# A graph-attention kernel on one core: TensorE's order across two edge steps, and attention logits in two PSUM banks instead of one

## The chip, the core and the metric

The kernel runs on one core of a Trainium2 chip. The metric is the device time of one execution in microseconds (us), of which the median over runs is compared. A profile of one execution gives the duration and the start of each instruction on TensorE (PE; its weight loads are PEld), VectorE (DVE), ScalarE (ACT), GpSimd (POOL) and on the DMA queues.

## What is computed

Two layers of graph attention over 625 nodes with 768 features and 20,000 edges, each with a residual or a layer norm around it. Layer 0 has 8 heads, layer 1 has one. The core of the reference for one layer:

```
fs = (x @ Ws + bs).reshape(-1, H, D)
fd = (x @ Wd + bd).reshape(-1, H, D)
e = jax.nn.leaky_relu(fs[src] + fd[dst], 0.2)
logits = jnp.einsum('ehd,hd->eh', e, attn)
m = jax.ops.segment_max(logits, dst, num_segments=N)
ex = jnp.exp(logits - m[dst])
denom = jax.ops.segment_sum(ex, dst, num_segments=N)
alpha = ex / denom[dst]
out = jax.ops.segment_sum(alpha[:, :, None] * fs[src], dst, num_segments=N)
return jax.nn.elu(out)
```

## The kernel before

The edges stand in order of their destination and are cut into tiles of 128 edges, each with destinations in one window of 32 nodes. Four tiles (lanes) make a **step**; a layer has 44 steps (`S`), run as 11 trips of 4 (`RING`), the first trip written out and ten in a hardware loop on each engine. Around the steps of a layer stand the projections before it and the node work behind it; the change does not touch these.

No scheduler decides the order: each engine's program is written by hand, engines meet by semaphores, and each engine runs its own list in order. In one step, for the four lanes at once:

- **Gather (POOL, L566).** Four indirect DMAs fetch the rows `fs[src]` into one of four slots of `gring`. A slot is free again when the weighted sums of the step that used it last are done (`agg_mm`).
- **Rows (PE, `rows_turned`, L1251 and L1252).** For each of six feature chunks c: four pairs of a transpose of `gring` (128x128, fp32) and a bf16 matmul that adds `fd[dst]`, into PSUM bank 2 + c % 3.
- **Rectify (ACT, `rectify`, L619).** The chunk's ReLU from PSUM into one of three buffers `rz`.
- **Dots (PE, `dots`, L1261).** Four 32-column matmuls (the profile counts two passes each, hence x8) of `rz` with the attention vector, summed over the six chunks into the logits. The logits stand in PSUM bank 5. Between dots 0 and dots 1 `linear_part` (L1268, L1271) adds the linear share of the leaky ReLU.
- **Maxima (DVE, `maxima`, L972 to L979).** Two scans and a subtraction, once dots 5 is done.
- **Exponential (ACT, L623), turned back (PE, `turned_back`, L1277 and L1278), copy (ACT, `copy_xT`, L629).** The weights are exponentiated, transposed into PSUM bank 6 and copied to `xT`.
- **Sums of weights (PE, `sums_of_weights`, L1287).** Small matmuls into bank 7, read by `merge` and `merge_rows` on DVE (L997 to L1013 in layer 0).
- **Weighted sums (PE, `weighted`, L1298 in layer 0, L1303 in layer 1)** of the gathered rows, with one-hot weights that DVE makes (`weigh`, L988), into banks 0 and 1; `merge_rows` adds them on DVE (L1015 in layer 0, L1019 in layer 1).

DVE also prepares the next step (`prepare`, L950 to L953) between the maxima and `weigh`.

PE's program runs one step behind itself in part: in step k's `edges` (L1307) stand the rows and all six dots of step k, and, in between, the turning back, the sums and the weighted sums of step k - 1. The order before, with r for rows and d for dots of step k: r0, r1, turned back (k-1), r2, d0, linear, d1, sums (k-1), r3, d2, r4, d3, weighted (k-1), r5, d4, d5. The kernel's functions that the change touches:

Of the kernel before, what the change touches and what calls it, by code (L numbers as in the profile page):

```python
# [5 lines left out]
def gnn_kernel(nc, x, src, dst, W1s, b1s, W1d, b1d, attn1, ln1_w, ln1_b,  # L6
               Wos, bos, Wod, bod, attno, lno_w, lno_b, out):
    f32, bf16, i32 = mybir.dt.float32, mybir.dt.bfloat16, mybir.dt.int32
    ALU, ACT, AX = mybir.AluOpType, mybir.ActivationFunctionType, mybir.AxisListType
# [46 lines left out]
    with ctx:  # L56
# [302 lines left out]
        def split(v, H):  # L359
            return v.rearrange("p (h d) -> p h d", h=H)  # L360

        fs_final = lambda l, k: 16 * (len(range(k, NC, 2)) * (l + 1))
        fd_final = lambda l: 16 * PIECES * LANES * NC * (l + 1)

# [231 lines left out]
        def _(act):  # L596
# [19 lines left out]
            def rectify(k, c):  # L616
                act.wait_ge(zT_mm, k * KC + (c + 1))
                least(act, dot_mm, k * KC + (c + 1 - ZB))
                nc.scalar.activation(rz[:, c % ZB, :], ps[:, 2 + c % ZB, :], ACT.Relu).then_inc(relu_done, 1)  # L619
# [16 lines left out]
            def edges(l, k, u, first=False):  # L636

                prev, b = k - 1, (u - 1) % 2
                rectify(k, 0)
                if not first:  # L640
                    exponential(prev, b)
                rectify(k, 1)
                if not first:
                    copy_xT(prev, b)
                rectify(k, 2)
                rectify(k, 3)
                if not first:
                    correction(l, prev)
                rectify(k, 4)
                rectify(k, 5)  # L650

            sqrt_var(1, rstd[:, 0:1])
# [56 lines left out]
        def _(ve):  # L709
# [255 lines left out]
            def maxima(k, u):  # L965


                b = u % 2
                ve.wait_ge(dot_mm, k * KC + KC)
                ve.wait_ge(prep_ready, k + 1)  # L970
                least(ve, fwd_done, k)
                scan(fwd[:, b, :], brow[:, b, 0:P], ps[:, 5, 0:P], fwd[:, 1 - b, P - 1:P], ALU.add, ALU.max)\  # L972
                    .then_inc(fwd_done, 1)
                ve.wait_ge(fwd_done, k + 1)
                least(ve, xT_mm, k - 1)
                scan(seg[:, b, ::-1], brow[:, b, 1:P + 1][:, ::-1], fwd[:, b, ::-1], NEG, ALU.add, ALU.max)\
                    .then_inc(seg_done, 1)
                ve.wait_ge(seg_done, k + 1)
                tt(prob[:, b, :], ps[:, 5, 0:P], seg[:, b, :], ALU.subtract).then_inc(dlt_ready, 1)  # L979

            def weigh(l, k, u):
                b = u % 2
# [7 lines left out]
            def merge(l, k, s, u, stores):  # L990

                b, H = u % 2, heads[l]
                now, old = acc[:, b, :], acc[:, 1 - b, :]
                sw = swc[:, ds(s, 1)]
                ve.wait_ge(den_mm, k + 1)
                least(ve, state_stored[b], stores)
                ts(absent[:, 0:H], ps[:, 7, 0:H], 0.5, NEG, ALU.is_lt, ALU.mult).then_inc(small_step, 1)  # L997
                ve.wait_ge(small_step, 3 * k + 1)
                tt(mt[:, 0:H], ps[:, 7, H1:H1 + H], absent[:, 0:H], ALU.add).then_inc(small_step, 1)
                ve.wait_ge(small_step, 3 * k + 2)  # L1000
                stt(now[:, ROW:ROW + H], old[:, ROW:ROW + H], sw, mt[:, 0:H], ALU.add, ALU.max).then_inc(small_step, 1)
                ve.wait_ge(small_step, 3 * k + 3)
                stt(d1[:, 0:H], old[:, ROW:ROW + H], sw, now[:, ROW:ROW + H], ALU.add, ALU.subtract).then_inc(d1_ready, 1)

            def merge_rows(l, k, u):
                b, H = u % 2, heads[l]
                now, old = acc[:, b, :], acc[:, 1 - b, :]
                ve.wait_ge(c1_ready, k + 1)
                if l == 0:
                    tt(now[:, D:D + H], old[:, D:D + H], c1[:, 0:H], ALU.mult)  # L1010
                    tt(split(now[:, 0:D], H), split(old[:, 0:D], H), bc(c1[:, 0:H], 2, HD), ALU.mult).then_inc(scaled, 1)
                    ve.wait_ge(scaled, k + 1)
                    tt(now[:, D:D + H], now[:, D:D + H], ps[:, 7, 0:H], ALU.add).then_inc(den_read, 1)  # L1013
                    ve.wait_ge(agg_mm, k + 1)
                    tt(halves(now[:, 0:D]), halves(now[:, 0:D]), ps[:, 0:2, 0:HALF], ALU.add).then_inc(merged, 1)  # L1015
                else:
                    stt(now[:, D:D + 1], old[:, D:D + 1], c1[:, 0:1], ps[:, 7, 0:1], ALU.mult, ALU.add).then_inc(den_read, 1)
                    ve.wait_ge(agg_mm, k + 1)
                    stt(halves(now[:, 0:D]), halves(old[:, 0:D]), c1[:, 0:1], ps[:, 0:2, 0:HALF],  # L1019
                        ALU.mult, ALU.add).then_inc(merged, 1)  # L1020
# [131 lines left out]
        def _(te):  # L1152
# [100 lines left out]
                              start=False, stop=True, skip_group_check=True)  # L1253
                last.then_inc(zT_mm, 1)

            def dots(k, c):
                te.wait_ge(relu_done, k * KC + (c + 1))
                if c == 0:
                    least(te, dlt_ready, k)
                for j in range(LANES):  # L1260
                    last = mm(ps[j * WIN:(j + 1) * WIN, 5, 0:P], attn32[:, c, :], rz[:, c % ZB, j * P:(j + 1) * P],  # L1261
                              start=(c == 0), stop=(c == KC - 1), skip_group_check=True)
                last.then_inc(dot_mm, 1)

            def linear_part(l, u):
                b, H = u % 2, heads[l]
                for j in range(LANES):
                    mm(ps[j * WIN:j * WIN + H, 5, 0:P], gring[:, u, j, D:D + H], ident[:, :],  # L1268
                       start=False, stop=False, skip_group_check=True)
                for j in range(LANES):  # L1270
                    mm(ps[j * WIN:j * WIN + H, 5, 0:P], fdw[0:FDP, b, j, D:D + H], hotT[0:FDP, b, j * P:(j + 1) * P],  # L1271
                       start=False, stop=False, skip_group_check=True)

            def turned_back(k, b):
                te.wait_ge(prob_ready, k + 1)
                least(te, xT_copied, k)
                turn(ps[:, 6, 0:P], prob[:, b, :], ident[:, :])  # L1277
                turn(ps[:, 6, P:2 * P], seg[:, b, :], ident[:, :]).then_inc(xT_mm, 1)  # L1278

            def sums_of_weights(l, k, b):  # L1280
                H = heads[l]
                te.wait_ge(xT_copied, k + 1)
                te.wait_ge(hot_ready, k + 1)
                least(te, den_read, k)
                for at, of, x0 in ((0, hot, 0), (H1, hotF, P)):
                    for j in range(LANES):
                        last = mm(ps[j * WIN:(j + 1) * WIN, 7, at:at + H], of[:, b, j, :],  # L1287
                                  xT[:, b, x0 + j * WIN:x0 + j * WIN + H], start=True, stop=True, skip_group_check=True)
                last.then_inc(den_mm, 1)

# [14 lines left out]
                last.then_inc(agg_mm, 1)  # L1305

            def edges(l, s, u, trip, first=False):  # L1307
                k, prev, b = l * S + s, l * S + s - 1, (u - 1) % 2
                te.wait_ge(rows_in[u], 16 * LANES * (l * LOOPS + trip + 1))
                te.wait_ge(prep_ready, k + 1)  # L1310
                rows_turned(k, u, 0)
                rows_turned(k, u, 1)
                if not first:
                    turned_back(prev, b)
                rows_turned(k, u, 2)
                dots(k, 0)
                linear_part(l, u)
                dots(k, 1)
                if not first:
                    sums_of_weights(l, prev, b)  # L1320
                rows_turned(k, u, 3)
                dots(k, 2)
                rows_turned(k, u, 4)
                dots(k, 3)
                if not first:
                    weighted(l, prev, (u - 1) % RING)
                rows_turned(k, u, 5)
                dots(k, 4)
                dots(k, 5)

            for l in range(2):
                if l:
                    for c in range(NC):
                        transposes(1, c)
                        project(1, 2 * c)
                        project(1, 2 * c + 1)
                te.wait_ge(proj_read, 2 * NC * (l + 1))
                for u in range(RING):
                    edges(l, u, u, 0, u == 0)
                with te.Fori(1, LOOPS) as i:  # L1340
                    for u in range(RING):
                        edges(l, i * RING + u, u, i)
                k = (l + 1) * S - 1
                turned_back(k, 1)
                sums_of_weights(l, k, 1)
                weighted(l, k, RING - 1)
# [24 lines left out]
```

## Time and profile before

| what | value |
|---|---|
| median of 3 runs | 1310.81 us (1309.43 to 1311.14) |
| time of the profiled execution | 1308.78 us |
| span of that execution | 1307.0 us |
| busy PE / PEld / DVE / ACT / POOL | 76% / 54% / 62% / 35% / 30% of the span |
| 200 to 600 us (steps of layer 0) | PE 372.16 us busy of 400, granted clock 1.00 |
| 780 to 1200 us (steps of layer 1) | PE 388.66 us busy of 420, granted clock 0.99 |

The span is the time between the first and the last instruction that the profile shows; the 1.78 us between it and the execution's time lie around it. A granted clock of 1.00 is TensorE's full 2.4 GHz. Matmuls overlap in the array and their ends are modelled, so what one costs is best read from the distance between starts.

### The profile page before, as it was taken

The page shows a single profiled execution, that of the slowest core. Times are in us where ns is not written, and L with a number is a line of the kernel's source. Part 1 is how long each engine was busy: PE and PEld are TensorE (multiplying, and loading weights), DVE is VectorE, ACT ScalarE, POOL GpSimd, SP SyncE. Part 2 cuts the span into 40 slices and gives each one's busy share as a digit, 9 for nine tenths or more (in the row PEclk, how much of TensorE's full clock was granted, in tenths as well). Part 3 has the DMA queues.
Part 4 walks back from the last instruction along what each step waited for, and adds up shares of the span by engine and source line. Part 5 has one row for each costly group of instructions (what it writes and reads, how often), then busy time and mean ns, then how long its engine had stood idle before and what let it go on. Part 6 is the DMA issues. An engine that isn't in the chain of part 4 may idle for free.

```text
span 1307.0 us, 38742 instructions
## 1 busy us (share of the span) xinstructions
PE 988.0 (76%) x15340; PEld 699.7 (54%) x15340; DVE 810.0 (62%) x2159; ACT 454.8 (35%) x953; POOL 393.1 (30%) x425
## 2 busy tenths in 40 slices
PE   3799059999999999995287919999999999998000
PEld 2555047777777777773154516666666666665000
DVE  5476237777777777774688634555555555555484
ACT  2000024444444444442544004444444444444131
POOL 1100404344343343421310042443434434330330
PEclk9699579999999999997597959999999999999555
DMA  6316737767667677653421274677676766762640
GB/s 225 136 46 123 275 137 219 228 200 227 217 206 227 207 225 221 199 195 143 151 80 43 62 247 130 203 228 216 207 234 202 223 221 201 232 207 98 217 136 23
DMA packets 76357, 235.90 MB, mean 180 GB/s; under 512 B 19306, under 2 KB 32095, under 8 KB 76052
## 3 DMA queue, kind: packets, MB, share of 16 engines
q0 software_dynamic: 31520, 156.30, 40.2%
q1 hardware_dynamic: 44788, 78.98, 17.2%
q8 instruction: 27, 0.44, 0.1%
q14 instruction: 22, 0.18, 0.0%
HBM read 185.83 MB, written 43.44 MB: 175 GB/s over the span
## 4 chain that ended last, share of the span: by engine, by line
PE 61%; ACT 12%; DVE 9%; DMA 5%; issue 3%; SPq 3%; POOL 0%; ACTq 0%; DVEq 0%; POOLq 0%
PE ps L1251 20%; PE ps L1261 12%; PE ps L1252 8%; ACT work L619 7%; PE ps L1175 7%; PE ps L1298 5%; PE ps L1303 4%; DMA gring<-in_x_dram 2%; PE ps L1277 2%; ACT prob L623 2%; DMA work<-dloc_rows 2%; ACT work L686 2%; PE ps L1268 2%; SPq L428 1%; SPq L382 1%
## 5 line engine op out<-in xcount | busy, mean ns | idle before, releaser
L566 POOL DMA_INDIRECT gring<-fs_table,srcq x352 | 339.4, 964 | 686.2 <-PE ps L1298 227.9
L619 ACT ACTIVATE work<-ps 128x512 f32<-128x512 f32 x528 | 315.9, 598 | 574.5 <-PE ps L1252 574.2
L1251 PE MATMUL ps<-ident,gring 128*128 128x128 f32 x2112 | 434.0, 287 | 80.0 <-DVE work L953 75.0
L1251 PEld LDWEIGHTS ps<-ident,gring 128*128 128x128 f32 x2112 | 302.6, 143 | 173.2 <-issue 144.9
L1252 PE MATMUL ps<-work 96*128 96x128 bf16 x2112 | 391.4, 222 | 0.0
L1261 PE MATMUL ps<-work,attn 128*32 128x128 f32 x4224 | 223.6, 284 | 29.4 <-ACT work L619 29.4
L1252 PEld LDWEIGHTS ps<-work 96*128 96x128 bf16 x2112 | 235.3, 111 | 0.0
L1175 PE MATMUL ps<-wts,gring 128*128 128x384 f32 x480 | 171.4, 521 | 5.8 <-ACT gring L606 2.9
L950 DVE COPY work<-fd 96x776 bf16 x352 | 115.3, 386 | 85.0 <-PE ps L1252 58.6
L1261 PEld LDWEIGHTS ps<-work,attn 128*32 128x32 f32 x4224 | 86.4, 109 | 109.7 <-issue 56.2
L1175 PEld LDWEIGHTS ps<-wts,gring 128*128 128x128 f32 x480 | 97.4, 205 | 75.5 <-issue 20.5
L972 DVE TENSOR_TENSOR_SCAN fwd<-brow,fwd,ps 128x128 f32<-128x128 bf16 x88 | 42.2, 480 | 101.3 <-PE ps L1261 101.3
L1019 DVE SCALAR_TENSOR_TENSOR acc<-acc,small,ps 128x768 f32<-128x768 f32 x44 | 44.6, 1014 | 81.0 <-PE ps L1303 81.0
L571 POOL DMA_INDIRECT work<-states,pidx x40 | 43.4, 1085 | 128.4 <-DMA states<-acc 71.5
L988 DVE TENSOR_TENSOR work<-work,xT 128x1024 f32<-128x1024 f32 (+1 forms) x88 | 65.5, 745 | 7.2 <-ACT xT L629 7.2
L1298 PE MATMUL ps<-gring,work 128*32 128x96 f32 x2816 | 67.7, 249 | 0.9 <-DVE work L988 0.9
L1303 PE MATMUL ps<-gring,work 128*32 128x384 f32 x704 | 65.7, 491 | 0.0
L1298 PEld LDWEIGHTS ps<-gring,work 128*32 128x32 f32 x2816 | 62.6, 111 | 0.9 <-DVE work L988 0.9
L1162 PE MATMUL ps<-ident,gring 128*128 128x128 f32 x60 | 10.8, 330 | 62.7 <-DVE gring L1095 46.1
L1277 PE MATMUL ps<-ident,prob 128*128 128x128 f32 x88 | 28.9, 329 | 31.4 <-ACT prob L623 31.4
L1015 DVE TENSOR_TENSOR acc<-acc,ps 128x768 f32<-128x768 f32 x44 | 42.0, 954 | 13.0 <-PE ps L1298 12.8
L953 DVE TENSOR_SCALAR work<-work,consts 96x512 bf16<-96x512 bf16 x88 | 30.0, 340 | 29.1 <-DMA work<-dloc_rows 29.1
(202 smaller groups left out, 927.9 us busy)
## 6 DMA issues: line engine op xcount, KB each, us to landing
states<-acc SPq DMA_DIRECT2D x88, 392.0 KB, 4.7
work<-dloc_rows SPq DMA_DIRECT2D x88, 96.0 KB, 5.1
fd<-pieces SPq DMA_DIRECT2D x120, 48.5 KB, 1.9
gring<-fs_table,srcq POOLq DMA_INDIRECT x352
fs_table<-tbls SPq DMA_DIRECT2D x10, 388.0 KB, 2.6
wts<-in_L_gnn_W1s_dram SPq DMA_DIRECT2D x1, 2304.0 KB, 10.0
wts<-in_L_gnn_W1d_dram SPq DMA_DIRECT2D x1, 2304.0 KB, 18.0
wts<-in_L_gnn_Wos_dram SPq DMA_DIRECT2D x1, 2304.0 KB, 21.2
```

The costliest lines, as they stand in the source:

```text
L566: po.indirect_dma_start(gring[:, u, j, :], None, fs_table[l], bass.IndirectOffsetOnAxis(ap=srcq[:, s * LANES + j:s * LANES + j + 1], axis=0))\
L619: nc.scalar.activation(rz[:, c % ZB, :], ps[:, 2 + c % ZB, :], ACT.Relu).then_inc(relu_done, 1)
L950: copy(fdw[0:FDP, b, j, :], fd3[0:FDP, ds(w, 1), :].rearrange("p a n -> p (a n)"))
L988: tt(hotW[:, :, 0:H, :], bc(hot[:, b, :, :], 2, H), bc(by_head, 3, WIN), ALU.mult).then_inc(hotW_ready, 1)
L1019: stt(halves(now[:, 0:D]), halves(old[:, 0:D]), c1[:, 0:1], ps[:, 0:2, 0:HALF], ALU.mult, ALU.add).then_inc(merged, 1)
L1175: last = mm(ps[:, b + hf, 0:HALF], hT[:, k, c * P:(c + 1) * P], wts[:, m, k, hf * HALF:(hf + 1) * HALF], start=(k == 0), stop=(k == KC - 1))
L1251: turn(out_of(j), gring[:, u, j, cols], ident[:, :])
L1252: last = mm(out_of(j), fdw[0:FDP, b, j, cols], hotT[0:FDP, b, j * P:(j + 1) * P], start=False, stop=True, skip_group_check=True)
L1261: last = mm(ps[j * WIN:(j + 1) * WIN, 5, 0:P], attn32[:, c, :], rz[:, c % ZB, j * P:(j + 1) * P], start=(c == 0), stop=(c == KC - 1), skip ...
L1277: turn(ps[:, 6, 0:P], prob[:, b, :], ident[:, :])
L1298: last = mm(ps[j * WIN:(j + 1) * WIN, h // (H1 // 2), at:at + HD], hotW[:, j, h, :], gring[:, u, j, h * HD:(h + 1) * HD], start=True, stop ...
L1303: last = mm(ps[j * WIN:(j + 1) * WIN, hf, 0:HALF], hotW[:, j, 0, :], gring[:, u, j, hf * HALF:(hf + 1) * HALF], start=True, stop=True, ski ...
```

## The change

The logits of even and odd steps get a bank each (5 and 7), and the sums of weights move from bank 7 into free columns of bank 6, beside the turned-back weights. On PE, dots c now stand one chunk later: behind rows c + 1 of the same step, and dots 5 behind rows 0 of the next step. Turning back, sums and weighted sums of the previous step each move back as well. The order after: r0, d5 (k-1), r1, d0, linear, r2, d1, turned back (k-1), r3, d2, sums (k-1), r4, d3, r5, d4, weighted (k-1). On ACT the exponential, the copy and the correction each stand one rectification later. The wait for the readers of the sums (`den_read`) moves from the sums to the turning back. DVE's order stays; its instructions read other PSUM addresses.

```diff
+        logits = lambda b: ps[:, 5 + 2 * b, 0:P]
+        sums = ps[:, 6, 2 * P:2 * P + 2 * H1]
...
                 rectify(k, 0)
+                rectify(k, 1)
                 if not first:
                     exponential(prev, b)
-                rectify(k, 1)
+                rectify(k, 2)
                 if not first:
                     copy_xT(prev, b)
-                rectify(k, 2)
                 rectify(k, 3)
+                rectify(k, 4)
                 if not first:
                     correction(l, prev)
-                rectify(k, 4)
                 rectify(k, 5)
...
-                tt(prob[:, b, :], ps[:, 5, 0:P], seg[:, b, :], ALU.subtract).then_inc(dlt_ready, 1)
+                tt(prob[:, b, :], logits(b), seg[:, b, :], ALU.subtract).then_inc(dlt_ready, 1)
...
-            def dots(k, c):
+            def dots(k, u, c):
                 te.wait_ge(relu_done, k * KC + (c + 1))
                 if c == 0:
-                    least(te, dlt_ready, k)
+                    least(te, dlt_ready, k - 1)
                 for j in range(LANES):
-                    last = mm(ps[j * WIN:(j + 1) * WIN, 5, 0:P], attn32[:, c, :], rz[:, c % ZB, j * P:(j + 1) * P],
+                    last = mm(logits(u % 2)[j * WIN:(j + 1) * WIN, :], attn32[:, c, :], rz[:, c % ZB, j * P:(j + 1) * P],
...
             def turned_back(k, b):
                 te.wait_ge(prob_ready, k + 1)
                 least(te, xT_copied, k)
+                least(te, den_read, k)
                 turn(ps[:, 6, 0:P], prob[:, b, :], ident[:, :])
...
                 te.wait_ge(hot_ready, k + 1)
-                least(te, den_read, k)
                 for at, of, x0 in ((0, hot, 0), (H1, hotF, P)):
                     for j in range(LANES):
-                        last = mm(ps[j * WIN:(j + 1) * WIN, 7, at:at + H], of[:, b, j, :],
+                        last = mm(sums[j * WIN:(j + 1) * WIN, at:at + H], of[:, b, j, :],
...
                 rows_turned(k, u, 0)
+                if not first:
+                    dots(prev, u - 1, KC - 1)
                 rows_turned(k, u, 1)
+                dots(k, u, 0)
+                linear_part(l, u)
+                rows_turned(k, u, 2)
+                dots(k, u, 1)
                 if not first:
                     turned_back(prev, b)
-                rows_turned(k, u, 2)
-                dots(k, 0)
-                linear_part(l, u)
-                dots(k, 1)
+                rows_turned(k, u, 3)
+                dots(k, u, 2)
                 if not first:
                     sums_of_weights(l, prev, b)
-                rows_turned(k, u, 3)
-                dots(k, 2)
                 rows_turned(k, u, 4)
-                dots(k, 3)
+                dots(k, u, 3)
+                rows_turned(k, u, 5)
+                dots(k, u, 4)
                 if not first:
                     weighted(l, prev, (u - 1) % RING)
-                rows_turned(k, u, 5)
-                dots(k, 4)
-                dots(k, 5)
...
                 k = (l + 1) * S - 1
+                dots(k, RING - 1, KC - 1)
                 turned_back(k, 1)
```

How this moves PE's instructions, at the two places where PE waited. In the rows below L1251 and L1252 are a lane's transpose and matmul of `rows_turned`, L1261 is dots (four matmuls a chunk), L1277 and L1278 are `turned_back`, L1298 is `weighted`; in the changed kernel each of these lines is 4 or 5 further down. In brackets stand the semaphores that an instruction waits for.

On PE before, the end of a step of layer 0 (the last pair of r5, then d4 and d5) and the start of the next one's r0:

```order
L1251 MATMUL ps<-ident,gring 128x128
L1252 MATMUL ps<-work 128x128
L1261 MATMUL ps<-work,attn 32x128 [waits relu_done]
L1261 MATMUL ps<-work,attn 32x128 x3
L1261 MATMUL ps<-work,attn 32x128 [waits relu_done]
L1261 MATMUL ps<-work,attn 32x128 x3
L1251 MATMUL ps<-ident,gring 128x128 [waits relu_done,prep_ready,rows_in3]
L1252 MATMUL ps<-work 128x128
```

On PE after, the same end of a step (d4, the weighted sums, the start of the next r0):

```order
L1265 MATMUL ps<-work,attn 32x128 [waits relu_done]
L1265 MATMUL ps<-work,attn 32x128 x3
L1302 MATMUL ps<-gring,work 32x96 [waits merged,hotW_ready]
L1302 MATMUL ps<-gring,work 32x96 x31
L1255 MATMUL ps<-ident,gring 128x128 [waits relu_done,prep_ready,rows_in3]
```

And on PE after, three pairs of r0 further on in that next step (the last pair of r0, d5 of the step before, the start of r1):

```order
L1255 MATMUL ps<-ident,gring 128x128
L1256 MATMUL ps<-work 128x128
L1265 MATMUL ps<-work,attn 32x128 [waits relu_done]
L1265 MATMUL ps<-work,attn 32x128 x3
L1255 MATMUL ps<-ident,gring 128x128 [waits relu_done]
L1256 MATMUL ps<-work 128x128
```

So d5 no longer follows r5 and d4 directly: the weighted sums and r0 of the next step stand between them.

On PE before, the place of the turning back (the last pair of r1, the two transposes of the step before, the start of r2):

```order
L1251 MATMUL ps<-ident,gring 128x128
L1252 MATMUL ps<-work 128x128
L1277 MATMUL ps<-ident,prob 128x128 [waits xT_copied,prob_ready]
L1278 MATMUL ps<-ident,seg 128x128
L1251 MATMUL ps<-ident,gring 128x128 [waits relu_done]
L1252 MATMUL ps<-work 128x128
```

On PE after, the same two transposes (behind d1, before r3):

```order
L1265 MATMUL ps<-work,attn 32x128 [waits relu_done]
L1265 MATMUL ps<-work,attn 32x128 x3
L1282 MATMUL ps<-ident,prob 128x128 [waits den_read,xT_copied,prob_ready]
L1283 MATMUL ps<-ident,seg 128x128
L1255 MATMUL ps<-ident,gring 128x128 [waits relu_done]
L1256 MATMUL ps<-work 128x128
```

They stood two rows groups behind d5 with nothing else between; now r1, d0, the linear part, r2 and d1 stand between d5 and them.

## Rows read from the trace of the kernel before

**Rows 1.** Stretches of layers 0, 1: us, busy by engine, PEclk, DMA share, GB/s.

```profile
200.00:600.00 400.00, 372.16 (x7930) 292.31 (x7922) 298.62 (x826) 176.75 (x373) 151.29 (x157) 1.00 0.68 209
780.00:1200.00 420.00, 388.66 (x6147) 267.16 (x6146) 234.35 (x770) 183.07 (x390) 154.11 (x160) 0.99 0.66 205
```

**Rows 2.** Waits of PE: line, waited for; total us, times, longest.

```profile
PE ps L1277 <- ACT prob L623: 31.4, 88, 1.7
PE ps L1261 <- ACT work L619: 29.4, 88, 0.6
```

**Rows 3.** PE's timeline, one step: start, us, line, shape, [idle before, releaser].

```profile
341.42 0.43 PE L1261 MATMUL ps<-work,attn 128*32 128x128 f32 x8 [0.33 <-ACT work L619]
341.77 0.33 PE L1251 MATMUL ps<-ident,gring 128*128 128x128 f32 x1
...
343.64 0.33 PE L1277 MATMUL ps<-ident,prob 128*128 128x128 f32 x1 [0.27 <-ACT prob L623]
...
343.92 0.27 PE L1251 MATMUL ps<-ident,gring 128*128 128x128 f32 x1
...
344.70 0.43 PE L1261 MATMUL ps<-work,attn 128*32 128x128 f32 x8
344.94 0.40 PE L1268 MATMUL ps<-ident,gring 128*8 128x128 f32 x8
...
345.22 0.40 PE L1261 MATMUL ps<-work,attn 128*32 128x128 f32 x8
345.44 0.29 PE L1287 MATMUL ps<-xT,work 128*32 128x8 f32 x16
345.66 0.33 PE L1251 MATMUL ps<-ident,gring 128*128 128x128 f32 x1
...
346.50 0.43 PE L1261 MATMUL ps<-work,attn 128*32 128x128 f32 x8
346.85 0.33 PE L1251 MATMUL ps<-ident,gring 128*128 128x128 f32 x1
...
347.69 0.43 PE L1261 MATMUL ps<-work,attn 128*32 128x128 f32 x8
347.93 1.51 PE L1298 MATMUL ps<-gring,work 128*32 128x96 f32 x64
349.37 0.33 PE L1251 MATMUL ps<-ident,gring 128*128 128x128 f32 x1
...
350.06 0.22 PE L1252 MATMUL ps<-work 96*128 96x128 bf16 x1
350.21 0.43 PE L1261 MATMUL ps<-work,attn 128*32 128x128 f32 x8
350.96 0.42 PE L1261 MATMUL ps<-work,attn 128*32 128x128 f32 x8 [0.33 <-ACT work L619]
351.32 0.33 PE L1251 MATMUL ps<-ident,gring 128*128 128x128 f32 x1
```

**Rows 4.** DVE's timeline, the same step.

```profile
341.91 0.48 DVE L972 TENSOR_TENSOR_SCAN fwd<-brow,fwd,ps 128x128 f32<-128x128 bf16 x1 [0.99 <-PE ps L1261]
...
345.45 1.21 DVE L988 TENSOR_TENSOR work<-work,xT 128x1024 f32<-128x1024 f32 x1
...
349.15 0.16 DVE L1013 TENSOR_TENSOR acc<-acc,ps 128x8 f32<-128x8 f32 x1
349.51 0.95 DVE L1015 TENSOR_TENSOR acc<-acc,ps 128x768 f32<-128x768 f32 x1 [0.20 <-PE ps L1298]
```

**Rows 5.** ACT's timeline, the same step: copy of the weights, last rectification.

```profile
344.26 0.38 ACT L629 ACTIVATE xT<-ps 128x256 f32<-128x256 f32 x1 [0.17 <-PE ps L1278]
...
350.32 0.60 ACT L619 ACTIVATE work<-ps 128x512 f32<-128x512 f32 x1 [1.92 <-PE ps L1252]
```

**Rows 6.** POOL's timeline: the first of a step's four gathers.

```profile
349.74 0.94 POOL L566 DMA_INDIRECT gring<-fs_table,srcq  x1 [4.74 <-PE ps L1298]
```

**Rows 7.** DMA issues: another indirect gather, count, median us to landing.

```profile
work<-states,pidx POOLq DMA_INDIRECT x40, 5.0
```

More of the change, by code:

```diff
@@ L971, in maxima @@
                 least(ve, fwd_done, k)
-                scan(fwd[:, b, :], brow[:, b, 0:P], ps[:, 5, 0:P], fwd[:, 1 - b, P - 1:P], ALU.add, ALU.max)\
+                scan(fwd[:, b, :], brow[:, b, 0:P], logits(b), fwd[:, 1 - b, P - 1:P], ALU.add, ALU.max)\
                     .then_inc(fwd_done, 1)
@@ L996, in merge @@
                 least(ve, state_stored[b], stores)
-                ts(absent[:, 0:H], ps[:, 7, 0:H], 0.5, NEG, ALU.is_lt, ALU.mult).then_inc(small_step, 1)
+                ts(absent[:, 0:H], sums[:, 0:H], 0.5, NEG, ALU.is_lt, ALU.mult).then_inc(small_step, 1)
                 ve.wait_ge(small_step, 3 * k + 1)
-                tt(mt[:, 0:H], ps[:, 7, H1:H1 + H], absent[:, 0:H], ALU.add).then_inc(small_step, 1)
+                tt(mt[:, 0:H], sums[:, H1:H1 + H], absent[:, 0:H], ALU.add).then_inc(small_step, 1)
                 ve.wait_ge(small_step, 3 * k + 2)
@@ L1012, in merge_rows @@
                     ve.wait_ge(scaled, k + 1)
-                    tt(now[:, D:D + H], now[:, D:D + H], ps[:, 7, 0:H], ALU.add).then_inc(den_read, 1)
+                    tt(now[:, D:D + H], now[:, D:D + H], sums[:, 0:H], ALU.add).then_inc(den_read, 1)
                     ve.wait_ge(agg_mm, k + 1)
@@ L1016, in merge_rows @@
                 else:
-                    stt(now[:, D:D + 1], old[:, D:D + 1], c1[:, 0:1], ps[:, 7, 0:1], ALU.mult, ALU.add).then_inc(den_read, 1)
+                    stt(now[:, D:D + 1], old[:, D:D + 1], c1[:, 0:1], sums[:, 0:1], ALU.mult, ALU.add).then_inc(den_read, 1)
                     ve.wait_ge(agg_mm, k + 1)
@@ L1267, in linear_part @@
                 for j in range(LANES):
-                    mm(ps[j * WIN:j * WIN + H, 5, 0:P], gring[:, u, j, D:D + H], ident[:, :],
+                    mm(logits(b)[j * WIN:j * WIN + H, :], gring[:, u, j, D:D + H], ident[:, :],
                        start=False, stop=False, skip_group_check=True)
                 for j in range(LANES):
-                    mm(ps[j * WIN:j * WIN + H, 5, 0:P], fdw[0:FDP, b, j, D:D + H], hotT[0:FDP, b, j * P:(j + 1) * P],
+                    mm(logits(b)[j * WIN:j * WIN + H, :], fdw[0:FDP, b, j, D:D + H], hotT[0:FDP, b, j * P:(j + 1) * P],
                        start=False, stop=False, skip_group_check=True)
```

## The prediction

> **What bounds the kernel now.** I read the stretches first. In the steps of either layer PE is busy 93% of the time at full granted clock, DVE 75% in layer 0 and 56% in layer 1, the DMA engines 68 and 66% [rows 1]. So PE sets the pace, and what it idles is the most that a new order can win. The list of waits names two idle places: before the turned-back weights, for the exponential, 31.4 us over 88 steps, and before dots, for the rectification, 29.4 us [rows 2]. Together 60.8 us, nearly 0.7 us a step.
>
> The timeline of one step shows how they arise [rows 3]. r0 starts at 341.77 and the next r0 at 351.32: a step is 9.55 us. At its end d4 starts at 350.21 and d5 only at 350.96, since d5 needs the rectification of r5: r5's last matmul starts at 350.06, the rectification at 350.32, lasts 0.60 [rows 5], and d5 follows 0.04 later. From a rows group's start to its earliest dots is thus 350.96 - 349.37 = 1.59 us, and only 0.84 of it is covered by the rows themselves. Then d5 (341.42) starts a chain over DVE and ACT (two scans, a subtraction, the exponential), and the turning back cannot start until 343.64, 2.22 later; r0 and r1 cover all but 0.27 of it [rows 3].
>
> **What the change removes.** Both waits, if the new order holds. I lay the new step out from distances between starts in [rows 3], which hold the switches between kinds of work:
>
> - rows, then dots: 0.84 (345.66 to 346.50); behind the turning back 0.78 (343.92 to 344.70).
> - dots, then rows: 0.36 (350.96 to 351.32); dots, then dots or another 32-column matmul: 0.24 (347.69 to 347.93), or 0.22 before the sums (345.22 to 345.44).
> - linear part, then dots: 0.28. Followed by rows it is not in the trace. I take 0.28 plus the 0.12 by which dots before rows exceed dots before 32-column work: 0.40. Bounds 0.28 and 0.52.
> - dots, then turning back: not in the trace. It too loads a full 128x128 array, so I take 0.36; bounds 0.24 and 0.48.
> - turning back 0.28, sums then rows 0.22, weighted then rows 1.44.
>
> In the new order: r0 0.84, d5 0.36, r1 0.84, d0 0.24, linear 0.40, r2 0.84, d1 0.36, turning back 0.28, r3 0.78, d2 0.22, sums 0.22, r4 0.84, d3 0.36, r5 0.84, d4 0.24, weighted 1.44. The sum is **9.10 us** a step against 9.55: 0.45 saved. The waits alone would be worth more (0.51 at d5, whose 0.75 behind d4 would be 0.24, and 0.27 at the turning back), but PE now changes between 128-column and 32-column work twelve times a step, where it was eight: 9.55 - 0.51 - 0.27 is 8.77, so the four new changes cost 0.33 together.
>
> **Whether the new order holds without a wait**, counted from r0's start at 0. Starts follow from the sum: d5 0.84, r1 1.20, d0 2.04, r2 2.68, d1 3.52, turning back 3.88, r3 4.16, d2 4.94, sums 5.16, r4 5.38, d3 6.22, r5 6.58, d4 7.42, weighted 7.66, next r0 9.10.
>
> *Rectification.* From each rows group to its dots there must be 1.59. It is 2.04, 2.32, 2.26, 2.06, 2.04 and, for r5 to d5 in the next step, 3.36. The exponential or the copy may push a rectification by its own length, 0.38 for the copy [rows 5]: still covered.
>
> *Turning back.* d5 at 0.84 plus 2.22 is 3.06. The exponential now also stands behind the second rectification, which runs from about 1.20 + 0.69 + 0.26 = 2.15 to 2.75; at worst this adds another 0.60, so 3.66 against 3.88. The new wait here, for DVE's last reading of the sums, is long past: that reading ends 7.40 after the scan (341.91 to 349.15 + 0.16 [rows 4]), in the step before.
>
> *Sums and weights.* The copy ends 1.00 after the turning back's start (343.64 to 344.26 + 0.38 [rows 3, 5]): 4.88, before the sums at 5.16. DVE's `weigh` comes 3.54 after the scan, and d5 leads to the scan in 0.49: 4.87, so it may wait some 0.1 for that copy. With its 1.21 it ends near 6.2 [rows 4], and the weighted sums need it at 7.66.
>
> *DVE's round in layer 0.* From the scan (1.33) to the end of L1013 is 7.40, so 8.8 with that 0.1. Then L1015 must wait for the weighted sums: it started 1.58 after them (347.93 to 349.51 [rows 3, 4]), so at 9.24, and lasts 0.95: until 1.09 of the next step. Queued behind it on DVE is the next scan, which PE allows at 1.33. DVE's own round, 7.40 + 0.95, is 8.35, under 9.10; it stays just off the path. In layer 1 DVE has less to do and PE the same share [rows 1]; I take the same saving there.
>
> *Gather.* The slot comes free later: the first gather started 7.97 after r0 (349.74 [rows 6]), now at about 9.47. So it has 3 x 9.10 - 9.47 = 17.8 us until its rows are needed, where it had 20.7. POOL idles 4.74 of 9.55 before it [rows 6], so four gathers take 4.8 to issue; an indirect gather of nearly as wide rows lands 5.0 after issue [rows 7]. That is 9.8, hidden. The shares of the DMA engines rise from 0.68 to some 0.71. SP's stores follow the merge and its loads the preparation, with landings far inside a step; nothing is queued differently there.
>
> **A rule weighed.** The four new switches cost some 0.08 each in this sum, because a next group starts before the modelled end of the last (d4 at 350.21 against 350.06 + 0.22, r0 at 351.32 against 350.96 + 0.42). If instead each new switch waited for the modelled end, it would cost 0.07 more (0.22 for 0.15, 0.42 for 0.36). The Trainium skill, TensorEngine Tiling (Array Packing), Key Properties, says that changing the tiling mode drains TensorE, which speaks against this change. By its letter the step would be 9.38; by the rows, in which switches of both directions already stand, 9.10. I take the rows, since they time the same switches in the same kernel, and keep the other as a rival.
>
> **The sum.** 43 steps in each layer hold the previous step's work: 86 x 0.45 = 38.7 us. Layer ends: the last d5 now follows the weighted sums directly, and L1015 (1.58 + 0.95 = 2.53 after their start) holds up the scan, which could start at 1.44 + 0.49 = 1.93: 0.6 lost, twice 1.2. The first step of a layer gains about as much (no wait at d5) as the d5 left over at the end costs; I set that to nothing. Net 37.5 from the profiled execution's 1308.8 is 1271.3. The median of the runs lies 2.0 above that execution, so I forecast **1273 us**. With the two switch costs at their bounds the step is 8.86 to 9.34; both at the far end at once is unlikely, so for the forecast's own range I take half, 0.12 a step: 10 us to either side, 1263 to 1283.
>
> **Rivals.**
>
> *Full drains.* Each added switch waits for the modelled end: step 9.38, 86 x 0.17 - 1.2 = 13.4 saved: 1297. Against it: the starts before modelled ends in rows 3. Chance 0.09.
>
> *The chain still shows.* L1015 to scan, exponential and turning back is late. It has 0.24 before it moves the scan and 0.82 more before PE notices. If 1.3 late, PE waits 0.2 a step: 86 x 0.25 - 1.2 = 20 saved, 1290. For it: layer 0's DVE leaves only 0.75 a step. Chance 0.08.
>
> *The waits come back whole at another place* (the sums, or d0), and switches eat the rest: no change, 1311. It needs 0.45 a step, and no wait above is nearer than 0.2 to showing. Chance 0.04.
>
> *Slower: the gather is late at r0.* Three steps must hold the 9.47 and the gather: a step is at least (9.47 + g) / 3. It is slower than 9.55 from g = 19.2 on, twice the 9.8 worked out. With g = 20 the step is 9.82 and the time 1309 + 86 x 0.27, with the layer ends about 1335. Against it: PE's list of waits has no gather in it. Chance 0.05.
>
> **Chances and range.** The forecast has 0.74. What a measurement of this kernel can tell from no change is 0.2%, 2.6 us. Forecast, drains and chain are faster: 0.91. Same 0.04, slower 0.05. The range takes the forecast's own and reaches up to the chain's 1290 with a little room: 1260 to 1293, which holds some 0.82.
>
> **What would show it.** Right: no wait of PE for the exponential or for dots inside the steps (only the two layer ends), starts of r0 some 9.1 apart, d5 to the turning back near 3.0, PE near 98% busy in the steps, DVE's idle before L972 shrinking from 0.99 to about 0.3, and L1015 waiting up to 0.4. Wrong: the linear part or dots before the turning back taking over 0.5; a wait named at rows for a gather; a scan that starts right at the end of L1015; or PE still idle before L1282.

## The result and the profile after

The changed kernel takes **1262.81 us** (median of 4 runs, 1260.96 to 1263.19) where the kernel before, run beside it, took 1310.97 (1309.43 to 1311.27): ratio 0.9637 [0.9622, 0.9651], 48.2 us less. Its profiled execution lasted 1260.96 with a span of 1259.2 us, 47.8 less than the span before. That lies in the range, near its lower end, and 10 us under the forecast's 1273: the gain is 10 us larger than the 37.5 worked out.

The page of the changed kernel: TensorE's busy time and the chain that ended last, by engine.

```profile
PE 995.8 (79%) x15340; PEld 694.2 (55%) x15340; DVE 806.3 (64%) x2159; ACT 463.1 (37%) x953; POOL 394.9 (31%) x425
...
PE 71%; DVE 9%; DMA 5%; ACT 3%; SPq 3%; issue 2%; POOL 0%; DVEq 0%; POOLq 0%
```

The same two stretches as in [rows 1], cut where the layers' steps now end (columns as there):

```profile
200.00:590.00 390.00, 382.55 (x8022) 293.95 (x8020) 305.19 (x841) 180.71 (x378) 152.98 (x158) 0.99 0.70 218
780.00:1150.00 370.00, 370.00 (x5799) 248.44 (x5796) 221.59 (x737) 176.98 (x367) 153.32 (x158) 1.00 0.74 227
```

PE is busy 98% of the time in layer 0 and all of it in layer 1, at a granted clock of 0.99 and 1.00; it was busy 93%. What is left of the waits in [rows 2], in the list of PE's waits of the changed kernel (total, times, longest):

```profile
PE ps L1282 <- ACT prob L627: 5.8, 4, 2.4
```

Of 88 waits for the exponential four are left, at the ends and beginnings of the layers; the wait for the rectification is gone from the list. One step of the changed kernel on PE, and where a pass of the loop over steps ends and PE jumps back (columns as in [rows 3]):

```profile
306.68 0.33 PE L1255 MATMUL ps<-ident,gring 128*128 128x128 f32 x1
...
307.51 0.43 PE L1265 MATMUL ps<-work,attn 128*32 128x128 f32 x8
307.87 0.33 PE L1255 MATMUL ps<-ident,gring 128*128 128x128 f32 x1
...
308.71 0.43 PE L1265 MATMUL ps<-work,attn 128*32 128x128 f32 x8
308.95 0.40 PE L1272 MATMUL ps<-ident,gring 128*8 128x128 f32 x8
...
309.34 0.33 PE L1255 MATMUL ps<-ident,gring 128*128 128x128 f32 x1
...
310.18 0.42 PE L1265 MATMUL ps<-work,attn 128*32 128x128 f32 x8
310.54 0.33 PE L1282 MATMUL ps<-ident,prob 128*128 128x128 f32 x1
...
314.33 1.51 PE L1302 MATMUL ps<-gring,work 128*32 128x96 f32 x64
315.77 0.33 PE L1255 MATMUL ps<-ident,gring 128*128 128x128 f32 x1
...
323.42 1.51 PE L1302 MATMUL ps<-gring,work 128*32 128x96 f32 x64
325.00 0.32 PE L1255 MATMUL ps<-ident,gring 128*128 128x128 f32 x1
```

r0 to r0 is 315.77 - 306.68 = 9.09, and no row waits. Counted from r0, d5 starts at 0.83, r1 at 1.19, d0 at 2.03, the linear part at 2.27, r2 at 2.66, d1 at 3.50, the turning back at 3.86, the weighted sums at 7.65: every start, these and the others, within 0.03 of the forecast. At the jump, weighted sums to r0 is 1.58 where it is 1.44 inside a pass: 0.14 more.

DVE in the same step:

```profile
306.81 0.95 DVE L1019 TENSOR_TENSOR acc<-acc,ps 128x768 f32<-128x768 f32 x1
308.01 0.48 DVE L976 TENSOR_TENSOR_SCAN fwd<-brow,fwd,ps 128x128 f32<-128x128 bf16 x1 [0.24 <-PE ps L1265]
...
310.50 1.42 DVE L954 COPY work<-fd 96x776 bf16 x4 [1.23 <-PE ps L1256]
```

The scan still waits for PE, but only 0.24 where it waited 0.99 in [rows 4]. That is one step: in the whole kernel 77 of 88 scans still wait for PE, where all 88 did, and behind seven of layer 0's nine jumps it does not (at 408.43 it starts 0.12 after the end of L1019). And the first of the step's gathers on POOL, as [rows 6]:

```profile
307.05 0.94 POOL L570 DMA_INDIRECT gring<-fs_table,srcq  x1 [4.23 <-PE ps L1302]
```

It starts 9.46 after the r0 of the step whose sums it waited for (306.68 - 9.09 = 297.59), where the forecast had 9.47; no r0 in the steps waits for a gather.

**Where the 47.8 us are.** The chain that ended last gives the start of every step's weighted sums. A step is plain when no jump back of PE lies in it. Three starts of before, with a jump between the first two, and three of the changed kernel, with the jump there too, and two of its layer 1 (start, us on the chain):

```profile
405.83 1.32 PE ps L1298 x64
415.78 1.33 PE ps L1298 x64
425.33 1.32 PE ps L1298 x64
```

```profile
396.61 1.33 PE ps L1302 x64
405.83 1.33 PE ps L1302 x64
414.93 1.33 PE ps L1302 x64
...
938.54 1.29 PE ps L1307 x16
947.59 1.29 PE ps L1307 x16
```

Before, a step of layer 0 is 9.55 and every fourth, behind the jump, 9.95 (415.78 - 405.83); in layer 1 they are 9.52 and 9.93 to 10.02, and the step after that one 9.60. After, it is 9.09 or 9.10, and every fourth 9.22 (405.83 - 396.61); in layer 1 all are 9.05. By such differences between starts:

- Plain steps: 9.555 to 9.093 in layer 0, 9.52 to 9.053 in layer 1, 42 intervals each: **39.0**.
- The steps behind the jump, with the few uneven ones of each layer's first passes: first to 43rd weighted sums falls by 21.4 in layer 0 and 24.4 in layer 1, together 45.8; less the 39.0 this leaves **6.8**.
- Layer ends: from a layer's first r0 to its first weighted sums and from the 43rd to the last: **1.9**.
- All that is outside the two loops: 0.1.

### The profile page after: what moved, and what is told of

It is laid out like the page before. It is cut to its first block, busy times and chain, and to the rows that moved or that the text cites. A ratio compares the mean times of both kernels' runs of the same rounds, so it can differ in the third digit from the quotient of the medians.

```text
span 1259.2 us, 38741 instructions
## 1 busy us (share of the span) xinstructions
PE 995.8 (79%) x15340; PEld 694.2 (55%) x15340; DVE 806.3 (64%) x2159; ACT 463.1 (37%) x953; POOL 394.9 (31%) x425
## 4 chain that ended last, share of the span: by engine, by line
PE 71%; DVE 9%; DMA 5%; ACT 3%; SPq 3%; issue 2%; POOL 0%; DVEq 0%; POOLq 0%
PE ps L1255 25%; PE ps L1265 15%; PE ps L1256 10%; PE ps L1179 7%; PE ps L1307 5%; PE ps L1302 5%; DMA gring<-in_x_dram 3%; DMA work<-dloc_rows 2%; PE ps L1282 2%; ACT work L690 2%; PE ps L1272 2%; SPq L432 1%; SPq L386 1%; PE ps L1291 1%; PE ps L1283 1%
## 5 line engine op out<-in xcount | busy, mean ns | idle before, releaser
L1255 PE MATMUL ps<-ident,gring 128*128 128x128 f32 x2112 | 447.5, 289 | 75.9 <-DVE work L957 74.9
L1255 PEld LDWEIGHTS ps<-ident,gring 128*128 128x128 f32 x2112 | 301.8, 143 | 182.2 <-issue 156.6
L1256 PEld LDWEIGHTS ps<-work 96*128 96x128 bf16 x2112 | 239.8, 114 | 0.0
L954 DVE COPY work<-fd 96x776 bf16 x352 | 113.1, 381 | 123.7 <-PE ps L1256 96.2
L1179 PE MATMUL ps<-wts,gring 128*128 128x384 f32 x480 | 168.4, 513 | 5.8 <-issue 3.8
L1265 PEld LDWEIGHTS ps<-work,attn 128*32 128x32 f32 x4224 | 83.4, 108 | 84.5 <-issue 84.5
L1023 DVE SCALAR_TENSOR_TENSOR acc<-acc,small,ps 128x768 f32<-128x768 f32 x44 | 44.6, 1015 | 76.2 <-PE ps L1307 76.2
L1166 PE MATMUL ps<-ident,gring 128*128 128x128 f32 x60 | 11.0, 335 | 63.6 <-DVE gring L1099 47.0
L1166 PEld LDWEIGHTS ps<-ident,gring 128*128 128x128 f32 x60 | 8.9, 173 | 67.0 <-DVE gring L1099 48.5
L610 ACT ACTIVATE gring<-ps 128x768 f32<-128x768 f32 x10 | 8.1, 808 | 99.6 <-PE ps L1166 99.6
```

Of the source, the lines that this page charges most:

```text
L954: copy(fdw[0:FDP, b, j, :], fd3[0:FDP, ds(w, 1), :].rearrange("p a n -> p (a n)"))
L1179: last = mm(ps[:, b + hf, 0:HALF], hT[:, k, c * P:(c + 1) * P], wts[:, m, k, hf * HALF:(hf + 1) * HALF], start=(k == 0), stop=(k == KC - 1))
L1255: turn(out_of(j), gring[:, u, j, cols], ident[:, :])
L1256: last = mm(out_of(j), fdw[0:FDP, b, j, cols], hotT[0:FDP, b, j * P:(j + 1) * P], start=False, stop=True, skip_group_check=True)
L1265: last = mm(logits(u % 2)[j * WIN:(j + 1) * WIN, :], attn32[:, c, :], rz[:, c % ZB, j * P:(j + 1) * P], start=(c == 0), stop=(c == KC - 1) ...
```

## The experiments

Kernels are told apart by what stands in their step on PE; line numbers are the changed kernel's unless said otherwise. The edits of experiments 1 to 3 are shown against the changed kernel, that of 4 against 3, that of 5 against 4, and those of 7 to 9 against the kernel before; all are cut.

**1. The banks alone.** Two banks for the logits and the sums beside the turned-back weights, as in the change, but PE's and ACT's orders of before.

```diff
                 rows_turned(k, u, 0)
-                if not first:
-                    dots(prev, u - 1, KC - 1)
                 rows_turned(k, u, 1)
-                dots(k, u, 0)
-                linear_part(l, u)
+                if not first:
+                    turned_back(prev, b)
                 rows_turned(k, u, 2)
...
+                dots(k, u, 5)
```

> The order of before on TensorE and ScalarE, with the new banks and the moved wait alone. Theory 1 (the starts on TensorE set the pace, and the gain is the two waits less the added switches): nothing moves, steps of 9.55 us, about 1311 us, and both waits of TensorE stay near 0.3 us a step. Rival (the second bank for the logits is what frees something, the order only uses it): some 10 us or more of the 48 are already here, under 1301 us.

Measured: 1312.94 against 1309.69, ratio 1.0022 [1.0013, 1.0032]. PE's waits there:

```profile
PE ps L1282 <- ACT prob L627: 33.6, 88, 1.7
PE ps L1265 <- ACT work L623: 29.1, 88, 0.3
```

Both waits of [rows 2] are there in full; plain steps are 9.55. The banks bring nothing by themselves (part of the 3 us more are steps behind the jump, 10.03 for 9.95; why, stayed open). The gain belongs to the order. The order with a single bank was not run, so whether it needs the second one is not shown: in the changed kernel d0 starts 1.20 after d5 (307.51 to 308.71), and DVE's subtraction, which reads the logits of d5's step, ends 1.76 after it (308.98 + 0.29), which speaks for it.

**2. Only d5 moved.** d5 of the previous step stands behind r0, the turning back stays behind r1, where it was. ACT's order of before.

```diff
                 rows_turned(k, u, 0)
                 if not first:
                     dots(prev, u - 1, KC - 1)
                 rows_turned(k, u, 1)
+                if not first:
+                    turned_back(prev, b)
+                rows_turned(k, u, 2)
                 dots(k, u, 0)
                 linear_part(l, u)
-                rows_turned(k, u, 2)
                 dots(k, u, 1)
-                if not first:
-                    turned_back(prev, b)
...
```

> One part of the change alone: dots 5 behind rows 0 of the next step; turning back, sums, weighted sums and the other dots stay where before has them. Theory 1: the wait at dots 5 goes, but the chain to the turning back now starts 1.2 us later and the turning back does not: it comes 2.22 after dots 5, at 3.06 of the step instead of 2.04, so TensorE waits some 1.0 there and a step is 10.0 us: about 1349 us, slower than before. Rival (each wait is worth its own part wherever the other work stands): the 0.5 us at dots 5 less two switches of 0.1, about 0.3 a step, some 1285 us.

Measured: 1334.36, ratio 1.0184 [1.0160, 1.0207]: 1.6 to 2.1% slower than before. PE's timeline, from d5 to the turning back, and the next step's turning back:

```profile
307.82 0.42 PE L1265 MATMUL ps<-work,attn 128*32 128x128 f32 x8
...
309.98 0.33 PE L1282 MATMUL ps<-ident,prob 128*128 128x128 f32 x1 [0.89 <-ACT prob L627]
...
319.90 0.33 PE L1282 MATMUL ps<-ident,prob 128*128 128x128 f32 x1 [0.89 <-ACT prob L627]
```

The wait at d5 is gone, and the wait at the turning back has grown from 0.27 to 0.89: the chain over DVE and ACT takes 2.16 from d5's start, and now only r1 covers it. The step is 319.90 - 309.98 = 9.92. So here, with ACT's order of before, the move of d5 must go with the move of the turning back, and the length of that chain, not the number of banks, sets where it may stand. The total is 24.7 above before where 84 steps of 0.365 make 30.7: in layer 0 the steps behind the jump are 10.01, only 0.09 above the others. That was the first sign that moving d5 also takes away the cost of PE's jump.

**3. d5 kept in its own step.** The change, with d5 behind the weighted sums of the same pass, at the step's end, and thus two switches less (ten for twelve).

```diff
                 rows_turned(k, u, 0)
-                if not first:
-                    dots(prev, u - 1, KC - 1)
                 rows_turned(k, u, 1)
...
                 if not first:
                     weighted(l, prev, (u - 1) % RING)
+                dots(k, u, 5)
```

> The changed kernel with dots 5 behind the weighted sums at the end of its own step instead of behind the next rows 0: ten switches a step instead of twelve. Theory 1 with the switch prices of the rows (0.09 into dots, 0.12 out of them): a step of 8.89 us in place of 9.09, about 1246 us; the scan starts right behind the add of the weighted sums, and the turning back still has some 0.8 us to spare. Rival 1 (VectorE is already the limit in layer 0): layer 0 keeps 9.09, layer 1 takes 8.85, about 1254 us. Rival 2 (a switch waits for the modelled end): 0.3 saved a step, about 1237 us.

Measured: 1256.80, ratio 0.9597 [0.9578, 0.9615], 0.4% under the change. Plain steps are 8.95 in layer 0 and 8.91 in layer 1, 0.14 under the change's in both, so the two switches less bring 0.07 each, where 0.1 was expected. Some 5 us of the gain are lost again in layer 0's first pass through the loop, where one interval is 12.59 and PE waits 2.3 for nothing the profile names. Carrying d5 over into the next step is not what the gain needs; the turning back's distance is.

**4. Six switches.** As experiment 3, with the dots in pairs: r0 r1, d0 and linear, r2, turned back, r3, d1 d2 and sums, r4 r5, d3 d4, weighted, d5.

```diff
                 rows_turned(k, u, 2)
-                dots(k, u, 1)
                 if not first:
                     turned_back(prev, b)
                 rows_turned(k, u, 3)
+                dots(k, u, 1)
                 dots(k, u, 2)
...
                 rows_turned(k, u, 4)
-                dots(k, u, 3)
                 rows_turned(k, u, 5)
+                dots(k, u, 3)
                 dots(k, u, 4)
```

> Order on TensorE in groups: rows 0, rows 1; dots 0, linear; rows 2, turning back, rows 3; dots 1, dots 2, sums; rows 4, rows 5; dots 3, dots 4, weighted sums, dots 5. Six switches a step in place of twelve. By TensorE's starts a step is 8.47 us. Theory 1 with VectorE's own round as the next limit in layer 0 (7.4 from scan to the last small add, 0.45 more before the copies as the changed kernel shows, 0.95 for the big add, in all 8.8 to 8.9): layer 0 at 8.9, layer 1 at 8.45, about 1228 us, and in layer 0 TensorE waits for the exponential or for the merge. Rival 1 (VectorE hides): both layers 8.45, about 1208 us. Rival 2 (switches cost nothing that matters): steps stay at 9.05 to 9.09, about 1263 us.

Measured: 1218.22, ratio 0.9298 [0.9278, 0.9317]. Layer 1's steps are 8.36, 0.55 under experiment 3 for four switches less: some 0.14 a switch, more than the 0.07 of experiment 3 and the 0.08 of the forecast. In layer 0 a pass of four steps goes 9.19, 8.39, 8.71, 8.77 from the jump on, 8.77 in the mean. DVE's timeline there:

```profile
400.03 0.94 DVE L1019 TENSOR_TENSOR acc<-acc,ps 128x768 f32<-128x768 f32 x1
400.90 0.47 DVE L976 TENSOR_TENSOR_SCAN fwd<-brow,fwd,ps 128x128 f32<-128x128 bf16 x1
...
403.37 1.36 DVE L954 COPY work<-fd 96x776 bf16 x4 [1.22 <-PE ps L1256]
...
408.80 0.95 DVE L1019 TENSOR_TENSOR acc<-acc,ps 128x768 f32<-128x768 f32 x1
```

The scan follows L1019 at once, and L1019 comes back after 408.80 - 400.03 = 8.77: DVE's round sets layer 0's step now, also over the pass. Its only idle time of size, 1.22, stands before the copies of L954. The timeline names PE there, but experiment 5 shows that it was not PE: in front of the copies DVE loads the next step's window numbers into registers (L941, L937 before). A reading of all such loads, first in the kernel before, then in the changed one (ns shortest/median/longest); in this experiment the median is 1206:

```profile
L937 DVEq TENSOR_LOAD <-wlist x88: 341/716/875, 149.9 to 1187.3; - x88
```

```profile
L941 DVEq TENSOR_LOAD <-wlist x88: 342/1148/1235, 151.3 to 1141.3; - x88
```

**5. The load ahead.** Experiment 4 with that load in front of the scans, where DVE waits for PE anyway.

```diff
+                at = windows_of(s + 1) if ahead else None
...
-                    prepare(k + 1, s + 1, u + 1, 16 * (l * (S // 2) + trip * 2 + (u + 1) // 2 + 1))
+                    prepare(k + 1, s + 1, u + 1, 16 * (l * (S // 2) + trip * 2 + (u + 1) // 2 + 1), at)
```

> The six-switch order with one thing moved on VectorE: the load of the four window numbers into registers stands before the scans instead of between the subtraction and the copies, where VectorE sat idle 1.2 us a step. Theory 1 (in layer 0 VectorE's round of 8.76 is the limit, TensorE's list of starts needs 8.40): layer 0 falls to 8.4 to 8.5, 43 x 0.3, about 1205 us; layer 1 stays at 8.37. Rival (the idle time is not the load but a wait that moves along, or the load now holds up the scan as long): no change, 1218 us.

Measured: **1207.38** against 1310.29, ratio 0.9217 [0.9200, 0.9233], the best version here. DVE (some lines are one further down in this kernel), and the loads:

```profile
403.39 0.95 DVE L1019 TENSOR_TENSOR acc<-acc,ps 128x768 f32<-128x768 f32 x1 [0.27 <-PE ps L1303]
...
405.45 1.33 DVE L954 COPY work<-fd 96x776 bf16 x4
...
411.80 0.95 DVE L1019 TENSOR_TENSOR acc<-acc,ps 128x768 f32<-128x768 f32 x1 [0.26 <-PE ps L1303]
```

```profile
L941 DVEq TENSOR_LOAD <-wlist x88: 340/344/362, 151.3 to 1085.7; - x88
```

No idle time before the copies, a load is 0.34, and L1019 waits for PE again: layer 0's step falls to 411.80 - 403.39 = 8.41.

**6. The same load ahead, in the changed kernel.** The edit of experiment 5 on the change itself.

> The changed kernel with the same move of the register load on VectorE. Theory 1 (in the changed kernel TensorE sets the pace and VectorE stands just off the path): VectorE gets about 1 us a step to spare and the time does not move, 1261 to 1263 us, steps of 9.09 and 9.05. Rival (VectorE is already part of the limit in layer 0): some us less in layer 0, under 1257 us.

Measured: 1265.48, ratio 0.9657 [0.9640, 0.9675]. Plain steps stay at 9.09 and 9.05. So in the changed kernel DVE is just off the path, as the forecast had it; the load's 1.15 costs nothing there. The 2.7 us above the change lie in layer 0's first pass, with intervals of 12.22 and 10.08; their cause is open.

**7 to 9. Whose jump?** In the kernel before, each engine's loop over a pass of four steps ends in a jump. Three kernels write two or three passes out in a row, each for one engine alone, so that half or two thirds of its jumps fall away. The edit for PE:

```diff
-                with te.Fori(1, LOOPS) as i:
-                    for u in range(RING):
-                        edges(l, i * RING + u, u, i)
+                with te.Fori(0, (LOOPS - 1) // 2) as i:
+                    for t in range(2):
+                        for u in range(RING):
+                            edges(l, i * (2 * RING) + (t + 1) * RING + u, u, i * 2 + (t + 1))
```

PE:

> Before, with TensorE's loop alone written out over two trips, so that a layer has 5 jumps back instead of 10. The step behind a jump takes some 0.40 us more in before (9.95 for 9.55) and 0.13 or nothing in the changed kernel. Theory 1 (that 0.40 is TensorE's own jump, which starts only when the waiting dots 5 is out and so delays rows 0, their rectification and the exponential behind it): ten jumps fewer, 4 us less, about 1306 us, ratio 0.997. Rival (the 0.40 is the jump of VectorE or ScalarE, which keep theirs): nothing, ratio 1.000.

ACT:

> Before, with ScalarE's loop alone written out over two trips. With TensorE's loop written out, the steps where only the other engines jump took some 9.74 us in layer 1, where a plain step takes 9.53 and one where all jump 9.95: about half of the 0.42 is left for VectorE and ScalarE. Theory 1a (that half is ScalarE's jump, which delays the exponential): every second one of the long steps falls from 9.95 to about 9.74. Theory 1b (it is VectorE's): no long step changes.

DVE:

> Before, with VectorE's loop alone written out over three trips. Theory 1b (half of what a step behind a jump takes more is VectorE's jump, on the chain from dots 5 to the exponential): two of three long steps fall from 9.95 to about 9.74. Theory 1a (it is ScalarE's): no long step changes. Should the longer body have to be fetched again each pass, as TensorE's was, steps of 12 us and more would show.

Measured: PE 1378.33, ratio 1.0523 [1.0497, 1.0549]; ACT 1308.55 and DVE 1315.05 in one run each, beside 1308.33. With ACT's or DVE's loop written out, steps behind PE's jumps stay 9.95 in layer 0 and 9.93 and more in layer 1, so neither jump is the cause. For PE, the weighted sums on the chain around a written-out boundary between passes (it lies between the last two), the wait with the most time that this kernel adds, and the packets that fetch instructions:

```profile
417.17 1.33 PE ps L1298 x64
426.73 1.32 PE ps L1298 x64
436.30 1.33 PE ps L1298 x64
```

```profile
PE ps L1251 <- issue: 49.6, 9, 6.5
```

```profile
q8 instruction: 138, 2.26, 0.6%
```

The starts are 9.56 and 9.57 apart: without PE's jump the 0.40 is gone in layer 0. In layer 1, two written-out boundaries of the same kernel, at the first of which DVE jumps while at the second it has left its loop (its last pass is written out behind it):

```profile
1151.02 1.29 PE ps L1303 x16
1160.76 1.29 PE ps L1303 x16
...
1236.25 1.29 PE ps L1303 x16
1245.78 1.29 PE ps L1303 x16
```

The step is 9.74 at the first, 0.22 over a plain one, and 9.53 at the second. So without PE's jump DVE's own jump shows in layer 1. The two do not add up: in the kernel before the step at that last boundary, where PE jumps and DVE does not, is 9.93, and in experiment 9 the step behind PE's jump stays 9.93 to 9.97 where DVE's is written out; only the next one falls from 9.60 to 9.52.

But the longer loop body of PE costs far more than it saves: 138 packets of instructions where 27 sufficed, nine waits of up to 6.5 us with no releaser, and steps of 17 to 20 us behind the remaining jumps. Neither theory had that.

## Why the prediction was right, and where its sum was short

**The mechanism and the step: right.** 9.10 was forecast, 9.09 and 9.05 came; the plain steps' 39.0 us stand against 38.7. The two waits are gone because of the distances, as experiments 1 and 2 show from both sides: with the banks and without the order both stay; with d5 moved and the turning back left, one goes and the other grows by 0.62.

**The two switches that no row of before had.** Linear part to rows: 0.39 (308.95 to 309.34), forecast 0.40. Dots to turning back: 0.36 (310.18 to 310.54), forecast 0.36. Rows to dots and back cost what [rows 3] show.

**Full drains: refuted.** Rows and the turning back start 0.36 after dots groups of a modelled 0.43 and 0.42, so a next group does not wait for the modelled end. The Trainium skill, TensorEngine Tiling (Array Packing), Key Properties, says that changing the tiling mode drains TensorE. Priced, as in the prediction, as a wait for the modelled end, this would have made the step 9.38; the trace gives 9.09. Whether the array empties before that end no trace here shows. Still, each switch has its price, 0.07 by experiment 3 and some 0.14 by experiment 4, whose six switches less brought 44.6 us more than the change, nearly as much as the change itself.

**The chain still shows: refuted here, and near.** The scan has 0.24 left, the forecast said 0.24 too. But DVE's round was forecast at 8.35 and is 9.09 - 0.24 = 8.85: the load of the window numbers has grown from a median of 0.72 to 1.15, which no term had. It cost nothing here (experiment 6) and set layer 0's step once PE was faster (experiment 4). Of the 0.75 that the sum left DVE a step, 0.24 was left, and 0.12 or less behind most jumps of layer 0; that it sufficed is luck as far as the sum goes. The late gather did not come either.

**The step that failed: the steps behind the jump.** The sum priced all 43 steps by one plain step. One in four was 9.95, and the 0.40 is PE's jump (experiment 7 in layer 0; in layer 1 the boundary at which DVE does not jump: 9.93 with PE's jump, 9.53 without). PE's timeline of the kernel before at a jump:

```profile
331.46 0.43 PE L1261 MATMUL ps<-work,attn 128*32 128x128 f32 x8 [0.33 <-ACT work L619]
332.14 0.33 PE L1251 MATMUL ps<-ident,gring 128*128 128x128 f32 x1 [0.26 <-issue]
...
334.09 0.32 PE L1277 MATMUL ps<-ident,prob 128*128 128x128 f32 x1 [0.34 <-ACT prob L623]
```

d5 is the last work before the jump and itself has just waited, so r0 follows after 0.68 instead of 0.36, r0's rectification comes as much later, and with it the exponential that stands behind it: d5 to turning back is 2.63 instead of 2.22. In the changed kernel the weighted sums stand before the jump, 64 matmuls (16 in layer 1) that wait for nothing, and 0.14 is left in layer 0, nothing in layer 1. That the jump costs less when work that waits for nothing is queued ahead of it fits all versions with moved dots: in layer 0 it is 0.12 in experiment 3 and 0.17 in experiment 5. In experiment 2 steps behind a jump keep 0.09 in layer 0, and in layer 1 two in a row keep 0.25 and 0.16, but at the boundary where DVE has left its loop and PE alone jumps the step is 9.93 and 9.88, a plain one: what is left there is not PE's jump. That PE goes through the jump while the queued matmuls run is argued from this, not shown. Together some **6.8 us** that the forecast left out.

**The layer ends: sign wrong, small.** The hold-up of the scan by L1019 is real: from the last d5 to the last weighted sums it was 606.04 - 601.71 = 4.33 before, and is 585.20 - 580.25 = 4.95, the 0.6 forecast. But the first step's gain is not eaten by the d5 left over, which starts 1.71 sooner after the 43rd weighted sums (580.25 - 578.93 = 1.32 for 601.71 - 598.68 = 3.03), more than the 1.5 by which the weighted sums themselves have moved back in the step. The first step keeps its gain: its wait at the turning back in layer 1, before and after:

```profile
792.88 0.33 PE L1277 MATMUL ps<-ident,prob 128*128 128x128 f32 x1 [1.62 <-ACT prob L623]
```

```profile
771.61 0.33 PE L1282 MATMUL ps<-ident,prob 128*128 128x128 f32 x1 [0.48 <-ACT prob L627]
```

So the ends bring 1.9 instead of costing 1.2. The gaps of 0.3, 6.8, 3.1 and 0.1 make up the 10.3 between 37.5 and 47.8. The forecast's own 10 us to either side were meant for the two switch prices, which came out within 0.01; what was missing came from terms that had no range, and that the sum of them still fell into the wider range owes something to luck.

## What to carry to other kernels

Before pricing a step, list the starts of all steps: where one in four is longer, it is a term of its own, and the change may take it too. Move a stage's consumer as far back as the chain to it is long, and move the whole chain: half of the move made this kernel slower. When PE is full, look at how often it changes the kind of work, and then at what the next engine idles before, even if the idle time is put down to PE.

## What the runs showed of the hardware

- A loop body can be too long for PE. Eight steps written out instead of four raised the instruction packets from 27 to 138 and the time by 68 us. On DVE, in one run, twelve steps instead of four made 52 packets of 22 and the step behind each of DVE's remaining jumps some 0.9 us longer; the run took 6.7 us more than the one beside it.
- A load into DVE's registers took 0.34 us in front of the scans (experiments 5 and 6). In front of the copies its median was 0.72 before and 1.15 in the changed kernel, and everything behind it on DVE waited; but in experiment 2, at the same place, it was 0.34. So the place alone does not make it slow; what does was not found.
- A jump back on PE cost 0.40 us a pass behind work that had waited, and 0.00 to 0.17 behind work that waited for nothing. A jump back on DVE alone cost 0.22 in layer 1 of experiment 7 and did not add to PE's.
